# Four dense and low-rank layers in one launch: first group of x loaded by chunk, small lists spread by TensorE, rounding work reordered

**Trace summary.** The page is one execution under the profiler, slowest core; times in us unless marked ns, Lnnn a source line. Parts: engine busy times, 40 slices in busy tenths (PEclk is TensorE's granted clock), DMA queues, the critical chain, the costliest instruction groups (busy, mean ns, idle before and its releaser), DMA issues.

```text
span 95.0 us, 1622 instructions
## 1 busy us (share of the span) xinstructions
PE 88.6 (93%) x481; PEld 74.1 (78%) x481; DVE 74.0 (78%) x133; ACT 55.7 (59%) x102; POOL 37.8 (40%) x58
## 2 busy tenths in 40 slices
PE   5997999999999999959999999999999999999940
PEld 4695978889888988738788888888888887888820
DVE  2353968999889998969999997999978869807730
ACT  6112759924999996997567458457547642254200
POOL 2021492041047934027999999860401403300000
PEclk9999999999999999999999999999999999999999
DMA  1779999999970299999996976025234034200203
GB/s 40 232 210 382 379 407 371 274 384 398 392 285 28 68 302 174 375 412 419 380 354 160 277 269 193 0 110 142 103 50 185 0 45 190 102 9 7 110 0 110
DMA packets 8942, 19.78 MB, mean 208 GB/s; under 512 B 998, under 2 KB 2534, under 8 KB 8934
## 3 DMA queue, kind: packets, MB, share of 16 engines
q1 hardware_dynamic: 8688, 19.54, 60.2%
q0 software_dynamic: 96, 0.01, 1.0%
q10 hardware_dynamic: 150, 0.13, 0.4%
HBM read 17.58 MB, written 2.10 MB: 207 GB/s over the span
## 4 chain that ended last, share of the span: by engine, by line
PE 80%; DMA 6%; ACT 4%; issue 4%; SPq 2%; DVEq 1%; DVE 0%
PE bank L787 8%; PE bank L788 8%; PE bank L752 7%; PE bank L751 7%; PE bank L794 7%; PE bank L756 7%; DMA x_raw<-xT_dram 6%; PE bank L809 5%; PE bank L725 4%; PE bank L714 4%; PE bank L713 4%; PE bank L712 4%; PE bank L767 3%; PE bank L696 2%; PE bank L797 2%
## 5 line engine op out<-in xcount | busy, mean ns | idle before, releaser
L455 DVE TENSOR_TENSOR x_lo<-x_raw,x_hi 128x1024 fp32r<-128x1024 f32 (+2 forms) x18 | 15.8, 897 | 1.2 <-ACT x_hi L309 0.8
L455 DVE TENSOR_TENSOR w_lo<-w_raw,w_hi 128x1024 fp32r<-128x1024 f32 (+2 forms) x17 | 15.9, 946 | 0.9 <-ACT w_hi L334 0.4
L787 PE MATMUL bank<-w_hi,x2T_hi 128*128 128x512 f32 x32 | 13.1, 408 | 1.1 <-ACT x2T_hi L387 1.1
L788 PE MATMUL bank<-w_lo,x2T_hi 128*128 128x512 f32 x32 | 12.6, 394 | 0.0
L256 POOL TENSOR_TENSOR a_scaled<-ab_raw 128x64 f32<-128x64 f32 x8 | 7.0, 873 | 13.6 <-DMA ab_raw<-ab_dram 13.6
L270 POOL TENSOR_TENSOR w_raw<-w_raw,identity_halo 128x256 f32<-128x256 f32 x8 | 7.2, 908 | 10.1 <-DMA w_raw<-w1T_dram 10.1
L387 ACT CAST x2T_hi<-bank 128x512 fp32r<-128x512 f32 x8 | 4.7, 587 | 9.1 <-PE bank L767 9.1
L270 POOL TENSOR_TENSOR x_raw<-x_raw,identity_halo 128x256 f32<-128x256 f32 x8 | 5.5, 693 | 8.6 <-DMA x_raw<-w1T_dram 8.6
L794 PE MATMUL bank<-w_hi,x2T_lo 128*128 128x512 f32 x32 | 8.7, 395 | 0.0
L455 DVE TENSOR_TENSOR h_cat<-bank,h_cat 32x128 fp32r<-32x128 f32 (+1 forms) x12 | 4.0, 331 | 5.7 <-ACT h_cat L363 5.4
L334 ACT CAST w_hi<-w_raw 128x1024 fp32r<-128x1024 f32 x8 | 8.3, 1050 | 0.0
(11 more groups left out here) (111 smaller groups left out, 226.4 us busy)
## 6 DMA issues: line engine op xcount, KB each, us to landing
w_raw<-w1T_dram SPq DMA_DIRECT2D x8, 512.0 KB, 8.0
x_raw<-w1T_dram SPq DMA_DIRECT2D x8, 512.0 KB, 7.1
ab_raw<-ab_dram SPq DMA_DIRECT2D x8, 288.5 KB, 3.2
out_dram<-w_raw SPq DMA_DIRECT2D x7, 256.0 KB, 3.3
w_raw<-ab_dram SPq DMA_DIRECT2D x6, 288.0 KB, 8.3
x_raw<-xT_dram SPq DMA_DIRECT2D x2, 512.0 KB, 8.2
w_raw<-w3T_dram SPq DMA_DIRECT2D x4, 256.0 KB, 9.2
x_raw<-xT_dram SPq DMA_DIRECT2D x2, 384.0 KB, 5.6
```

The lines of the kernel that those rows point to most:

```text
L455: return nc.vector.tensor_tensor(out_, full, hi.bitcast(F32), ALU.subtract)
L787: nc.tensor.matmul(ps, hi[:, tokens(c)], w3_hi[:, c, :], start=(c == 0), stop=False)
L788: nc.tensor.matmul(ps, hi[:, tokens(c)], w3_lo[:, c, :], start=False, stop=False)
```

**Starting point.**

| | before |
|---|---|
| time, median of 3 runs (lowest to highest) | 97.17 us (96.86 to 98.18) |
| time of the profiled execution | 96.84 us |
| its span | 95.0 us |
| TensorE busy (PE) | 88.6 us, 93% |
| VectorE busy (DVE) | 74.0 us, 78% |
| ScalarE busy (ACT) | 55.7 us, 59% |
| GpSimd busy (POOL) | 37.8 us, 40% |
| chain that ended last | PE 80%, DMA 6%, ACT 4%, issue 4% |

**Reference program.**

```python
# layer 0: dense + bias + low rank (rank 16), adapters by batch
result = einsum('bsd,od->bso', x, base_weight) + base_bias
h = einsum('bsd,brd->bsr', x, lora_A_w[adapter_ids]); x = x + result + einsum('bsr,bor->bso', h, lora_B_w[adapter_ids])
# layer 1: one 512 x 512 matrix for each batch
x = x + einsum('bsi,boi->bso', x, weight[adapter_ids])
# layer 2: masked mean over features, convolution of 5 taps along the tokens, gate
y = einsum('bet,bt->be', x, mask) / length
x = x + x * sigmoid(conv(y, conv_w))[:, :, None]
# layer 3: dense + bias + scaled low rank
x = x + x @ weight.T + bias + scale * low_rank(x)
```

**Patch.** The first group of x and w0 is loaded as chunk pairs (w0 chunk, x chunk) instead of x chunks 1 to 3 by batch pairs. The second chunk of layer 0 runs with moving operands of 512 columns instead of two halves of 256; VectorE rounds its x. Lengths, taps and bias 0 are loaded as rows on ScalarE's queue, and TensorE spreads them over the partitions by a product with ones and a transpose behind the first chunk. The band is made while the first group's chunks come. On ScalarE, `w1` of batch 0 (first half) is rounded ahead of `h` of the first group, and around batch 0 of layer 3 `raise_x2T(0)` comes ahead of `raise_w1(2, ...)`; VectorE's order follows.

```diff
+        row, lengths_int = sb("row", [1, TAPS + B]), sb("lengths_int", [1, B], I32)
+        bias0_rows, ones = masked[0:C, 0:P], sb("ones", [1, P])
+        spread = sb("spread", [P, TAPS + B + C])
+        conv_taps, length, bias0_cols = spread[:, 0:TAPS], spread[:, TAPS:TAPS + B], spread[:, TAPS + B:]
...
-        ps_low = bank[6]
+        ps_low, ps_spread = bank[6], bank[5][:, 0:TAPS + B + C]
...
-                             xT[batches, :, first * S:end * S].rearrange("b p n -> p b n")).then_inc(loaded, DMA)
+            def load_x_chunk(c, batches, loaded):
+
+                sp.dma_start(x_raw[0][:, batches, c, :], xT[batches, :, c * S:(c + 1) * S].rearrange("b p n -> p b n")).then_inc(loaded, DMA)
...
             sp.dma_start(w0_raw[:, 0, HALVES[1]], w0T[:, HALVES[1]]).then_inc(w0_first_loaded, DMA)
-            load_x_chunks(0, 1, PAIRS[0], x_first_loaded[0])
-            load_x_chunks(0, 1, PAIRS[1], x_first_loaded[1])
+            for k in range(2):
+                load_x_chunk(0, PAIRS[k], x_first_loaded[k])
             sp.dma_start(w0_raw[:, 0, HALVES[0]], w0T[:, HALVES[0]]).then_inc(w0_loaded[0], DMA)
-            load_chunk(w0_raw, w0T, 1, w0_loaded)
-            for k in range(2):
-                load_x_chunks(1, C, PAIRS[k], x_rest_loaded[k])
-            sp.dma_start(half_of(w0_raw, 1), w0T[:, 2 * D:].rearrange("p (c n) -> p c n", c=2)).then_inc(w0_loaded[2], DMA)
+            for c in range(1, C):
+                load_chunk(w0_raw, w0T, c, w0_loaded)
+                load_x_chunk(c, slice(0, GROUP), x_chunk_loaded[c])
...
-                add_identity(w0_raw, c, w0_loaded[min(c, 2)], w0_plus_i)
-            pool.dma_start(conv_taps[:, :], conv_w.partition_broadcast(P)).then_inc(taps_and_lengths_loaded, DMA)
-            pool.dma_start(length_int[:, :], len_dram.partition_broadcast(P)).then_inc(taps_and_lengths_loaded, DMA)
-            pool.dma_start(bias0_cols[:, :], bias0.rearrange("o (c p) -> p (o c)", p=P), allow_slow_non_contiguous=True).then_inc(bias0_loaded, DMA)
+                add_identity(w0_raw, c, w0_loaded[c], w0_plus_i)
...
+            def raise_w0_halves(c):
+
+                act.wait_ge((w0_first_loaded, w0_loaded[1])[c], DMA)
+                nc.scalar.copy(w0_hi[:, c, HALVES[1]], w0_raw[:, c, HALVES[1]]).then_inc(w0_half_hi_ready, 1)
+                act.wait_ge(w0_plus_i, c + 1)
+                nc.scalar.copy(w0_hi[:, c, HALVES[0]], w0_raw[:, c, HALVES[0]]).then_inc(w0_hi_ready, 1)
...
+            act.dma_start(lengths_int[:, :], len_dram[:, :]).then_inc(lengths_loaded, DMA)
+            act.dma_start(row[:, 0:TAPS], conv_w[:, :]).then_inc(taps_and_bias0_loaded, DMA)
+            act.dma_start(bias0_rows, bias0.rearrange("o (c p) -> (o c) p", p=P)).then_inc(taps_and_bias0_loaded, DMA)
+            for c in range(2):
+                raise_w0_halves(c)
...
             for c in range(2, C):
                 raise_w0(c)
+                raise_x(0, c)
...
+            raise_w1(0, 0)
             raise_h0(0)
-            for half in range(2):
-                raise_w1(0, half)
+            raise_w1(0, 1)
...
                 raise_a0(b)
-            for oc in range(C):
-                raise_x1T(0, oc)
+            raise_x1T(0, 0)
...
                 raise_b0(b)
+            for oc in range(1, C):
+                raise_x1T(0, oc)
...
-            for c in range(C - 1):
+            for c in range(C):
...
-            raise_w3(C - 1)
+            raise_b3(0)
...
-            raise_b3(0)
-            for half in range(2):
-                raise_w1(2, half)
-            for b in range(B):
+            raise_x2T(0)
+            raise_w1(2, 0)
+            copy_x2(1)
+            gate_rows(0)
+            raise_h3(0)
+            raise_w1(2, 1)
+            for oc in (2, 3):
+                raise_x1T(1, oc)
+            raise_w1(3, 0)
+            raise_b3(1)
+            for b in range(1, B):
                 raise_x2T(b)
-                if 0 < b and b + 2 < B:
+                if b + 2 < B:
                     raise_w1(b + 2, 1)
                 if b + 1 < B:
                     copy_x2(b + 1)
-                if b == 0:
-                    raise_x1T(1, 2)
                 gate_rows(b)
                 raise_h3(b)
-                if b == 0:
-                    raise_x1T(1, 3)
                 if b + 3 < B:
...
+            def raise_x_second():
+                dve.wait_ge(x_chunk_loaded[1], DMA)
+                nc.vector.tensor_copy(by_batch(x_hi[0], 1), x_chunk(0, 1)).then_inc(x_second_hi_ready, 1)
...
-            raise_x_half(0, 0)
-            lower_x_half(0, 0)
-            raise_x_half(0, 1)
-            lower_w0_first(HALVES[1], w0_first_hi_ready, w0_first_lo_ready)
-            lower_x_half(0, 1)
-            lower_w0_first(HALVES[0], w0_hi_ready, w0_lo_ready)
-            raise_x_half(1, 0)
-            lower_x_half(1, 0)
-            lower_w0(1)
-            lower_x_half(1, 1)
+            raise_x_half(0)
+            lower_x_half(0)
+            raise_x_half(1)
+            lower_w0_half(0)
+            lower_x_half(1)
+            dve.wait_ge(lengths_loaded, DMA)
+            nc.vector.tensor_copy(row[:, TAPS:], lengths_int[:, :]).then_inc(row_ready, 1)
+            lower_w0_other_half(0)
+            raise_x_second()
+            lower_x(0, 1)
+            lower_w0_half(1)
+            lower_w0_other_half(1)
+            dve.wait_ge(spread_done, 1)
+            nc.vector.tensor_copy(spread[:, :], ps_spread).then_inc(spread_ready, 1)
+            dve.wait_ge(spread_ready, 1)
+            for t in range(2):
+                add_to_band(t)
             for c in range(2, C):
                 lower_x(0, c)
-            for c in range(2, C):
                 lower_w0(c)
+            for t in range(2, TAPS):
+                add_to_band(t)
+            nc.vector.reciprocal(inv_length[:, :], length).then_inc(inv_length_ready, 1)
...
-            dve.wait_ge(taps_and_lengths_loaded, 2 * DMA)
-            nc.vector.tensor_copy(length[:, :], length_int[:, :]).then_inc(length_ready, 1)
-            dve.wait_ge(identity_ready, 1)
-            make_band()
-            dve.wait_ge(length_ready, 1)
-            nc.vector.reciprocal(inv_length[:, :], length[:, :]).then_inc(inv_length_ready, 1)
+            lower_w1(0, 0)
             lower_h0(0)
-            for half in range(2):
-                lower_w1(0, half)
-            for oc in range(C):
...
-                lower_x1T(0, oc)
+            lower_w1(0, 1)
             for b in range(GROUP, B):
                 lower_a0(b)
+            lower_x1T(0, 0)
             for b in range(GROUP, B):
                 lower_b0(b)
-            lower_w1(1, 0)
+            for oc in range(1, C):
+                lower_x1T(0, oc)
+            for half in range(2):
+                lower_w1(1, half)
+            lower_w3(0)
             lower_h0(1)
-            lower_w1(1, 1)
+            for c in range(1, 3):
...
+                lower_w3(c)
             lower_x1T(1, 0)
-            lower_w3(0)
             sum_x2(0)
-            lower_w3(1)
-            lower_w3(2)
...
             lower_b3(0)
+            lower_h3(0)
             lower_w1(2, 0)
-            lower_h3(0)
...
+            def spread_rows():
+
+                pe.wait_ge(ones_ready, 1)
+                pe.wait_ge(identity_ready, 1)
+                pe.wait_ge(row_ready, 1)
+                pe.wait_ge(taps_and_bias0_loaded, 2 * DMA)
+                nc.tensor.matmul(ps_spread[:, 0:TAPS + B], ones[:, :], row[:, :], start=True, stop=True)
+                nc.tensor.transpose(ps_spread[:, TAPS + B:], bias0_rows, identity[0:C, 0:C]).then_inc(spread_done, 1)
...
-                pe.wait_ge(w0_hi_ready, 2)
-                for k in range(2):
...
-                    for oc in range(C):
-                        nc.tensor.matmul(ps_l0[0][oc][:, rows], w0_hi[:, 1, oc * P:(oc + 1) * P], x_hi[0][:, 1, rows], start=False, stop=False)
...
+                pe.wait_ge(x_second_hi_ready, 1)
+                for ocs, ready in (((2, 3), w0_half_hi_ready), ((1, 0), w0_hi_ready)):
+                    pe.wait_ge(ready, 2)
+                    for oc in ocs:
+                        nc.tensor.matmul(ps_l0[0][oc][:, :], w0_hi[:, 1, oc * P:(oc + 1) * P], x_hi[0][:, 1, :], start=False, stop=False)
+                pe.wait_ge(x_lo_ready, 1)
+                for oc in (2, 3, 1, 0):
+                    nc.tensor.matmul(ps_l0[0][oc][:, :], w0_hi[:, 1, oc * P:(oc + 1) * P], x_lo[0][:, 1, :], start=False, stop=False)
+                for ocs, ready in (((2, 3), w0_half_lo_ready), ((1, 0), w0_lo_ready)):
+                    pe.wait_ge(ready, 2)
+                    for oc in ocs:
+                        nc.tensor.matmul(ps_l0[0][oc][:, :], w0_lo[:, 1, oc * P:(oc + 1) * P], x_hi[0][:, 1, :], start=False, stop=False)
...
+                    if oc == 2 and c == 0:
+                        pe.wait_ge(spread_ready, 1)
...
             layer0_first_chunk()
+            spread_rows()
```

(119 more changed lines are left out.)

**Outcome.** New time over old: 0.9846, so faster.

The changed kernel took 96.0 us (median of 20 runs, 95.05 to 96.78), the kernel before 97.32 us (20 runs): ratio 0.9846, 95% interval 0.982 to 0.9872. It is 1.5% faster. The ratio of each experiment is against the kernel before as timed beside it (97.06 or 97.09 us). The span of the profiled execution fell from 95.0 to 93.7 us.

A forecast was written before the change was run, and what follows sets the result against it. The prediction took TensorE to bound the kernel, busy 88.6 of 95.0 us. Its terms, 0.5 + 1.0 - 0.2 = 1.3 us off, gave 95.8 us, range 95.0 to 97.2.

The forecast's parts named there:

- The sum: Whole kernel: 0.5 us from the second chunk plus 1.0 us from the gap, less 0.2 us of added products: 1.3 us off.
- the second chunk: Layer 0 on TensorE: twelve full-width products take 2.73 us instead of 3.28 us for 24 half-width ones, so 0.5 us goes.
- the closed gap ahead of layer 3 of batch 0: TensorE's 1.06 us gap there closes when ScalarE rounds x2T before w1 of batch 2: about 1.0 us off.
- the spreading products: Two tiny products added on TensorE for the lists: about 0.2 us more.
- the start of the second chunk: Layer 0: x lands perhaps 0.3 us earlier, but rounding takes about as much longer, so the start stays near 9 us.
- the band's move: Band and lists leave VectorE's busy stretch at 21 us; TensorE did not wait there, so worth nothing.
- The feared side: Lists land at 10 us, TensorE loses about 1.2 us before the second chunk; without the gap's gain 98.1 us; slower 0.08.

**Why the prediction was right, and where its terms were not.**

**The main cause.** The kernel became 1.5% faster (97.32 to 96.0 us) because of its new start. Layer 0's second chunk gets its x sooner, so that TensorE no longer waits for it, and runs at full width, which puts TensorE 0.77 us ahead by layer 1. In the new order the early band is needed to keep that lead: with the band alone put back late the kernel took 98.06 us (ratio 1.0109, interval 1.0033 to 1.0185). About 0.3 us more are gained behind TensorE's last product. With the start alone and the engines' old order the kernel took 95.79 us against 97.09 us before (ratio 0.9876, interval 0.9811 to 0.9942). With the new order alone it took 97.97 us against 97.06 us (ratio 1.0093, interval 1.0053 to 1.0134). In the whole change the two together make 0.9846 (0.982 to 0.9872), not distinguishable from the start alone. The new order thus pays for itself only on top of the early band, and then about breaks even.

**The sum was right, in part by luck.** The prediction took 0.5 us for the second chunk and 1.0 us for the closed gap ahead of layer 3 of batch 0, less 0.2 us for the spreading products: 1.3 us off, and 1.32 us were measured. But errors cancelled. In the traces the start gave 0.77 us by layer 1 instead of 0.3 us. Everything from there to the last product added 0.17 us instead of 1.0 us (TensorE reached that product 0.94 us earlier, at 90.03 instead of 90.97 us). And the last 0.3 us, behind that product, were in no term.

**The start was underrated.** Full width was to save 0.5 us, the start of the second chunk to stay near 9 us because a longer rounding would eat the earlier landing, and the spreading products to cost 0.2 us on top. Full width saved 0.45 us (2.83 instead of 3.28 us). VectorE began to round that x 0.55 us earlier (8.01 instead of 8.56 us) and took only 0.14 us longer (0.43 instead of 0.29 us). The spreading products took 0.38 us (8.38 to 8.76 us), but in time in which TensorE had waited for x before (0.48 us). So the second chunk started at 8.76 instead of 9.00 us, and the third at 11.59 instead of 12.28 us.

**The gap did close, but its gain was paid for.** Rounding x2T (layer 3's transposed x) ahead of w1 was to save 1.0 us. The gap of 1.06 us is gone. Put back behind w1, though, x2T costs only 0.46 us on TensorE from the product with h to layer 3, and the kernel's ratio is 0.9917 (0.9881 to 0.9952). And the new order made TensorE wait 0.93 us at that product, because VectorE takes the low part of h behind both halves of w1(1) and the first chunk of w3: VectorE did it from 35.68 us, ScalarE had the high part done by 34.48 us. In the old order with the same start there is no such wait, and the old gap of 1.07 us stands. About 0.7 us of the new wait (an estimate) was lost beside GpSimd, as the section on the hardware shows: the two subtractions of w1(1) took 3.04 us together, two of the same size without GpSimd beside them 2.36 us (changed kernel first).

```profile
32.01 3.04 DVE L456 TENSOR_TENSOR x_lo<-x_raw,x_hi 128x1024 fp32r<-128x1024 f32 x2
```

```profile
24.49 2.36 DVE L455 TENSOR_TENSOR w_lo<-w_raw,w_hi 128x1024 fp32r<-128x1024 f32 x2 [0.40 <-ACT w_hi L334]
```

**The step that failed: the band's move priced at nothing.** The prediction gave the band's move out of VectorE's busy stretch nothing, since before the change TensorE did not wait for VectorE at 21 us. That describes the kernel before; it says nothing of how much slack there was. With the band put back in the changed kernel, TensorE waits 1.85 and 1.61 us for the two h, and the kernel takes 98.06 us. From 21 to 36 us VectorE (DVE) is busy 14.49 of 15.00 us in the changed kernel (first line) and was 13.76 us in the kernel before (second), so its work there sets TensorE's pace once TensorE is ahead or a step is put in front of h.

```profile
21.00:36.00 15.00, 14.68 (x79) 12.32 (x78) 14.49 (x21) 12.57 (x24) 7.11 (x11) 1.00 0.90 305
```

```profile
21.00:36.00 15.00, 15.00 (x85) 13.06 (x84) 13.76 (x26) 12.71 (x23) 6.96 (x11) 1.00 0.71 253
```

Each line has the stretch, its length, then the busy us of PE, PEld, DVE, ACT and POOL. The same shows in a run in which VectorE had to wait 0.66 us for a rounded x chunk at 12.8 us: at 32.8 us it was still 0.77 us behind the changed kernel.

**The feared side did not come.** The small lists landing late were to be the strongest way to lose. They landed in time: VectorE converted the lengths at 5.12 us, and TensorE spread the lists at 8.38 us right behind the first chunk.

**Open.** No run separates the parts of the start (the loads by chunk, the full width, the lists), or shows why less time passes behind the last product: 3.66 to 3.73 us in the six traces with the new start, 3.98 and 4.03 us in the two with the old one. Nor is it settled how much the early band adds in the old order (ratios 0.9876 with it and 0.9928 without, intervals overlapping), or whether a smaller change of VectorE's order, h ahead of w3, would win the 0.93 us back (a run with it measured 0.9855, 0.9781 to 0.9929). Layer 3 of batch 0 itself became 0.28 us shorter (4.03 us from its start to layer 1 of batch 2 before, 3.75 us after). In the traces 0.11 us of that lie at its first product, whose successor started 0.33 us later behind the old gap and 0.22 us later without one, and 0.12 us ahead of its product with h, whose low part VectorE now takes ahead of w1(2) and not behind it.

**What to carry to other kernels.**

An engine that nobody waits for may still be full: before giving a moved step the price of nothing, look at its busy share in that stretch and at how long before its consumer it delivers. When steps are reordered to close a gap, follow each step that was pushed back to its own consumer; here the closed 1.06 us came with a new wait of 0.93 us four microseconds earlier. A lead won at the start reaches the end only if every engine that feeds the leader has idle time to follow.

**What the runs showed of the hardware.**

VectorE's subtractions are not of one length. In the changed kernel the same 128 x 1024 subtraction took 1.22 us while GpSimd did nothing, and 1.46 and 1.66 us where it began during GpSimd's addition of an identity; GpSimd's own addition took 0.64 us in one place and 0.81 and 0.94 us where it began during such a subtraction. VectorE's timeline first, then GpSimd's:

```profile
21.36 1.22 DVE L456 TENSOR_TENSOR w_lo<-w_raw,w_hi 128x1024 fp32r<-128x1024 f32 x1
...
23.72 1.23 DVE L456 TENSOR_TENSOR w_lo<-w_raw,w_hi 128x1024 fp32r<-128x1024 f32 x1 [0.23 <-ACT w_hi L330]
...
32.01 1.46 DVE L456 TENSOR_TENSOR x_lo<-x_raw,x_hi 128x1024 fp32r<-128x1024 f32 x1
33.39 1.66 DVE L456 TENSOR_TENSOR x_lo<-x_raw,x_hi 128x1024 fp32r<-128x1024 f32 x1
```

```profile
19.43 0.64 POOL L274 TENSOR_TENSOR w_raw<-w_raw,identity_halo 128x256 f32<-128x256 f32 x1 [0.52 <-DMA w_raw<-w1T_dram]
24.63 0.81 POOL L274 TENSOR_TENSOR x_raw<-x_raw,identity_halo 128x256 f32<-128x256 f32 x1 [4.56 <-DMA x_raw<-w1T_dram]
...
31.75 0.64 POOL L274 TENSOR_TENSOR x_raw<-x_raw,identity_halo 128x256 f32<-128x256 f32 x1 [0.58 <-DMA x_raw<-w1T_dram]
33.02 0.94 POOL L274 TENSOR_TENSOR x_raw<-x_raw,identity_halo 128x256 f32<-128x256 f32 x1 [0.63 <-DMA x_raw<-w1T_dram]
```

In these four overlaps the instruction that began second ended a fixed time behind the end of the first: the subtractions 33.47 - 32.39 = 1.08 us and 35.05 - 33.96 = 1.09 us behind GpSimd's addition, the additions 25.44 - 24.95 = 0.49 us and 33.96 - 33.47 = 0.49 us behind VectorE's subtraction. So here the two took turns. No run was made to test this. The Trainium skill, "SBUF — State Buffer", section "Who interferes with whom", says that a VectorE instruction with two inputs in SBUF contends with a GpSimd instruction that reads SBUF. The overlaps agree with that, and so do the x1T subtractions, which read one input from PSUM and took 0.74 to 0.75 us each from 30.0 to 32.1 us while GpSimd was busy for most of that time.

The second chunk's start also moved from run to run: 8.00, 8.21, 8.22, 8.55, 8.67 and 8.76 us in the six traces with the new start. Its x landed between 7.49 and 8.18 us, but TensorE waited for it by more than 0.1 us in one trace alone (0.66 us, the start at 8.67 us); in the other five it came from the spreading products, which began between 7.63 and 8.38 us. A comparison of two single traces is blind below about half a microsecond there.
